# One block without barriers, a residual kept up to a constant per token, and three attention inputs turned before they are normalised

**Trace summary.** How to read it: one execution, slowest core, us unless ns; L and a number is a source line. 1 busy time by engine, 2 the same in 40 slices (tenths; PEclk the granted TensorE clock), 3 DMA queues, 4 the chain that set the end, 5 groups by cost and what they waited for, 6 DMA issues and landing times. The chain is left out here.

```text
span 361.7 us, 7638 instructions; the slowest of 8 cores (356.3 to 361.7 us)
## 1 busy us (share of the span) xinstructions
PE 302.3 (84%) x3090; PEld 203.1 (56%) x3090; DVE 197.2 (55%) x604; ACT 149.2 (41%) x260; POOL 15.6 (4%) x33
## 2 busy tenths in 40 slices
PE   0448987998989897999889798998987999898982
PEld 0236763654646554898655373654446777674561
DVE  3455987526365646112564627646757877734443
ACT  3324541372543264645326271342336773211442
POOL 2001210000000003000000000000021000100100
PEclk9999987999989999999999999999999999858998
DMA  7999996000000000000000000000000000000000
GB/s 180 297 330 330 333 327 242 2 2 0 2 2 1 2 2 0 2 1 0 2 2 2 1 0 2 0 2 2 2 0 4 2 4 0 5 4 0 2 0 15
DMA packets 2306, 19.01 MB, mean 53 GB/s; under 512 B 224, under 2 KB 992, under 8 KB 1376
## 3 DMA queue, kind: packets, MB, share of 16 engines
q1 hardware_dynamic: 2272, 18.53, 16.1%
HBM read 18.40 MB, written 0.13 MB: 51 GB/s over the span
## 5 line engine op out<-in xcount | busy, mean ns | idle before, releaser
L276 PE MATMUL PS<-masks 128*128 128x512 bf16 x222 | 59.5, 397 | 9.5 <-PEq L106 4.5
L276 PEld LDWEIGHTS PS<-masks 128*128 128x128 bf16 x222 | 20.3, 103 | 39.9 <-issue 10.8
L1158 ACT ACTIVATE big<-PS 128x1536 f32<-128x1536 f32 (+4 forms) x25 | 26.7, 1091 | 33.3 <-PE PS L1058 33.3
L135 ACT ACT_TABLE_LOAD x31 | 39.8, 1283 | 1.4 <-PEq L2363 0.7
L1024 PE MATMUL PS<-masks 128*128 128x256 bf16 (+1 forms) x128 | 24.4, 285 | 3.0 <-DVE qk L1176 1.5
L1172 DVE TENSOR_REDUCE turned<-PS 128x4 f32<-128x512 f32 (+2 forms) x24 | 20.3, 888 | 10.1 <-PE PS L1036 10.1
L444 ACT ACTIVATE sd<-mv 128x2 f32<-128x2 f32 x18 | 3.7, 204 | 45.4 <-DVE mv L371 36.2
L1024 PEld LDWEIGHTS PS<-masks 128*128 128x128 bf16 x128 | 11.2, 97 | 13.6 <-DVE qk L1176 5.5
L467 PE MATMUL PS<-w_first,R 128*128 128x128 f32 x26 | 6.7, 325 | 13.7 <-DVE R L403 11.0
L1351 ACT ACTIVATE big<-PS,w_l_attend 128x256 f32<-128x256 f32 x32 | 13.6, 478 | 10.5 <-PE PS L1317 10.5
L1058 PE MATMUL PS<-qk 32*128 32x128 f32 (+2 forms) x320 | 17.4, 331 | 0.0
(11 more groups left out here) (347 smaller groups left out, 563.6 us busy)
## 6 DMA issues: line engine op xcount, KB each, us to landing
w_l_up<-in_l_up SPq DMA_DIRECT2D x2, 2048.0 KB, 32.8
w_l_down<-in_l_down SPq DMA_DIRECT2D x2, 2048.0 KB, 38.7
w_l_experts<-in_l_experts SPq DMA_DIRECT2D x1, 3038.0 KB, 14.5
w_l<-in_l SPq DMA_DIRECT2D x1, 2993.5 KB, 54.5
w_l_attend<-in_l_attend SPq DMA_DIRECT2D x1, 1724.0 KB, 21.3
w_l_mixer<-in_l_mixer SPq DMA_DIRECT2D x1, 864.0 KB, 46.9
w_l_mixer<-in_l_mixer SPq DMA_DIRECT2D x1, 529.0 KB, 16.1
w_l_mixer<-in_l_mixer SPq DMA_DIRECT2D x1, 256.0 KB, 4.3
```

The costliest lines, as they stand in the source:

```text
L135: act.preload_act_table(func)
L276: pe.matmul(self.PS[:, bank, :], self.ident_bf[:], self.masks[:, 0:512].bitcast(BF16), start=True, stop=True)
L1158: act.activation(ex[g % 2][:, :, c0:c1], PS[:, base:base + 4, c0:c1], ACT.Exp, scale=scale).then_inc(exp_ready, 1)
```

**Old kernel.**

| | before |
|---|---|
| time, median of 3 | 362.26 us |
| profiled execution: its slowest core's span | 361.7 us (cores 356.3 to 361.7) |
| PE busy, matmuls | 302.3 us (84%), x3090 |
| PE weight loads busy | 203.1 us (56%) |
| DVE busy | 197.2 us (55%), x604 |
| ACT busy | 149.2 us (41%), x260 |
| POOL busy | 15.6 us (4%), x33 |
| dummies, line 276 | x222, 59.5 us |
| ACT table loads | x31, 39.8 us |
| mean granted TensorE clock, per die | 0.963 and 0.979 |

**Task.**

```python
def _layernorm(x, axis=-1, eps=1e-05):
    m = jnp.mean(x, axis=axis, keepdims=True)
    v = jnp.var(x, axis=axis, keepdims=True)
    return (x - m) / jnp.sqrt(v + eps)
...
    x = x + _layernorm(_L0_attn_ref(_layernorm(x, axis=-1), L0_attn_input_norm_w, L0_attn_a_log, L0_attn_c_out, L0_attn_d_skip, L0_attn_ff_norm_w, L0_attn_ff_fc_w, L0_attn_ff_proj_w), axis=-1)
```

```python
        def qk_norm(x):
            return x * jax.lax.rsqrt(jnp.mean(x * x, axis=-1, keepdims=True) + EPS)
```

**Patch.** The sections become stretches of one block, fourteen of them with three banks of 44 semaphores: there is no barrier, each engine signals that it has passed a stretch, SyncE clears the bank before it, and the engines wait for that clearing from the fourth stretch on. The output norms add the scaled value to the residual without subtracting its mean, so the residual is off by a constant per token; GpSimd puts it right ahead of the last experts, and the last norm subtracts as before. `turn_raw` transposes three attentions' inputs (global and local of layer 1, layer 2) as they are; the centring goes into the projection weights (`prepare`, with the matrix `centre`), the scale into the values and into the epsilon of the per-head norm. The tokens are loaded first and the masks third, and dummies are issued from the load on, with ten more during the scan. Blank lines are left out of the diff.

```diff
+NSIG, BANKS = 44, 3
+SPARE = 6
+WARM_START, WARM_SCAN = 2, 10
 WARM_STATS, WARM_VAR, WARM_SD, WARM_ADDED = 3, 2, 2, 6
 WARM_CHOOSE, WARM_PAIRS, WARM_SUMS, WARM_LEVEL = 6, 8, 3, 1
 WARM_WIDE, WARM_FINISH, WARM_SOFT, WARM_BACK = 3, 4, 3, 2
+WARM_RAW, WARM_PREPARE = 2, 2
...
+        bank = net.banks[turn % BANKS]
+        net.free_sems = list(bank)
+        kept = {sem.num for sem in net.banks[(turn - 1) % BANKS]} if turn else set()
+        net.done = {name: end for name, end in net.done.items() if end[0].num in kept or name in net.landed}
+        net.seen = {name: {num: count for num, count in seen.items() if num in kept or num in net.landed_nums}
+                    for name, seen in net.seen.items()}
+        net.done.update({g: (net.landed[g], 16) for g in self.groups})
         net.warm = net.warm | set(self.groups)
...
-        self.block.__exit__(*exc)
+        if turn >= BANKS:
+            wiped = turn - BANKS + 1
+            @net.block.tensor
+            def _(pe):
+                pe.wait_ge(net.wiped, wiped)
...
+    def close(self):
+        net, turn = self.net, self.turn
+        @net.block.tensor
+        def _(pe):
+            pe.sem_inc(net.passed["pe"], 1)
...
+        if turn:
+            @net.block.sync
+            def _(sp):
+                for name in ("pe", "act", "dve", "pool"):
+                    sp.wait_ge(net.passed[name], turn + 1)
+                old = net.banks[(turn - 1) % BANKS]
+                sp.sem_clear(range(old[0].num, old[-1].num + 1))
+                sp.sem_inc(net.wiped, 1)
...
-    order = ["l0_mixer", "l0_experts", "l1_mixer", "masks", *list(GROUPS)[4:]]
-    with net.stage("load", "x_landed cleared act_chain zeroed") as (block, x_landed, cleared, act_chain, zeroed):
...
-            sp.dma_start(net.packed["first"][:], net.w_dram["first"]).then_inc(net.landed["first"], 16)
             sp.dma_start(net.X[:], x_d).then_inc(x_landed, 16)
             for g in order:
...
+            net.ends["pool"] = (cleared, 3)
+            pool.wait_ge(net.landed["l1_mixer"], 16)
+            pool.tensor_scalar(net.scaled_centre[:], w["centre"][:], w["L1a_n1"][:, 0:1], None, ALU.mult).then_inc(scaled, 1)
+            net.scaled_centre_ready = (scaled, 1)
...
+        @block.tensor
+        def _(pe):
+            pe.wait_ge(net.landed["masks"], 16)
+            net.warm.add("masks")
+            net.keep_warm(pe, WARM_START)
...
-                last.then_inc(var_ready, 1)
+                aggregate(net, dve, chain, centre).then_inc(var_ready, 1)
                 sds += 1
                 if add_to is not None:
-                    dve.wait_ge(var_ready, s + 1)
-                    for t in range(NT):
-                        dve.tensor_scalar(tok[:, t, :], src[:, t, :], net.mv[:, t, 0:1], None, ALU.subtract).then_inc(tok_ready, 1)
-                    toks += NT
+                    if exact:
+                        dve.wait_ge(var_ready, s + 1)
+                        for t in range(NT):
+                            dve.tensor_scalar(tok[:, t, :], src[:, t, :], net.mv[:, t, 0:1], None, ALU.subtract).then_inc(tok_ready, 1)
+                        toks += NT
+                        dve.wait_ge(tok_ready, toks)
+                        src = tok
                     dve.wait_ge(sd_ready, sds)
-                    dve.wait_ge(tok_ready, toks)
                     chain.link(dve.reciprocal(net.rs[:], net.sd[:]))
                     for t in range(NT):
-                        ins = dve.scalar_tensor_tensor(out=add_to[:, t, :], in0=tok[:, t, :], scalar=net.rs[:, t, 0:1],
+                        ins = dve.scalar_tensor_tensor(out=add_to[:, t, :], in0=src[:, t, :], scalar=net.rs[:, t, 0:1],
                                                        in1=add_to[:, t, :], op0=ALU.mult, op1=ALU.add)
...
             load_table(net, act, ACT.Sqrt)
             net.after(act, "act")
-            sds = 0
+            sds = at = 0
+            if prepare:
+                act.wait_ge(prepared, 1)
+            for _, matrix, _ in prepare:
...
@@ -447,26 +523,134 @@
             if table is not None:
                 load_table(net, act, table)
+        if recentre is not None:
+            @block.gpsimd
+            def _(pool):
+                pool.wait_ge(tok_ready, NT)
+                for t in range(NT):
+                    pool.tensor_scalar(recentre[:, t, :], recentre[:, t, :], net.mv[:, t, 0:1], net.mean0[:, t, 0:1],
+                                       ALU.subtract, ALU.add).then_inc(centred, 1)
+                net.ends["pool"] = (centred, NT)
         if T is not None:
             @block.tensor
             def _(pe):
                 net.after(pe, "pe")
-                net.keep_warm(pe, WARM_STATS)
-                sds = toks = 0
+                at = 0
+                for by, matrix, ready in prepare:
+                    for sem, count in ready:
+                        pe.wait_ge(sem, count)
+                    ins = pe.matmul(PS[:, SPARE, at:at + matrix.shape[1]], by, matrix, start=True, stop=True, skip_group_check=True)
+                    at += matrix.shape[1]
+                if prepare:
...
+                if not prepare:
+                    net.keep_warm(pe, WARM_STATS)
+                sds = 0
...
                     net.keep_warm(pe, WARM_ADDED if add_to is not None else WARM_SD)
-                    if s < len(passes) - 1:
...
                 tok = net.R if tok is None or once is not None else tok
                 for t in range(NT):
...
-    net.half_turned = (T_ready, 1) if T is not None else None
...
...
+        net.need(*need)
+        stats_taken, net.stats_taken = net.stats_taken, False
+        source_ready = [(added, t + 1) for t in range(NT)] if steps else net.written_tiles
+        roots = 2 if once is not None else 1
+        @block.vector
+        def _(dve):
+            net.after(dve, "dve")
+            chain = Chain(dve, dve_chain)
+            for s, (y, _, _, _, _, _, add_to) in enumerate(steps):
+                if s or not stats_taken:
+                    for t in range(NT):
+                        last = dve.bn_stats(net.stats[:, t, :], y[:, t, :])
+                    chain.link(last)
+                aggregate(net, dve, chain, True).then_inc(var_ready, 1)
+                dve.wait_ge(sd_ready, s + 1)
+                chain.link(dve.reciprocal(net.rs[:], net.sd[:]))
+                for t in range(NT):
+                    dve.scalar_tensor_tensor(out=add_to[:, t, :], in0=y[:, t, :], scalar=net.rs[:, t, 0:1],
+                                             in1=add_to[:, t, :], op0=ALU.mult, op1=ALU.add).then_inc(added, 1)
+            if steps or not stats_taken:
+                for t in range(NT):
+                    if steps:
+                        dve.wait_ge(added, t + 1)
+                    last = dve.bn_stats(net.stats[:, t, :], src[:, t, :])
+                chain.link(last)
+            aggregate(net, dve, chain, kind == "ln").then_inc(var_ready, 1)
+            dve.wait_ge(sd_ready, len(steps) + roots)
+            if once is not None:
+                dve.reciprocal(net.rs_twice[:], net.sd_twice[:])
+            chain.link(dve.reciprocal(net.rs[:], net.sd[:]))
+            net.ends["dve"] = (dve_chain, chain.n)
+            net.rs_ready = (dve_chain, chain.n)
+        @block.tensor
+        def _(pe):
+            net.after(pe, "pe")
+            net.keep_warm(pe, WARM_STATS)
+            for s in range(len(steps)):
+                pe.wait_ge(var_ready, s + 1)
+                net.keep_warm(pe, WARM_VAR)
+                pe.wait_ge(sd_ready, s + 1)
+                net.keep_warm(pe, WARM_RAW)
+            for t in range(NT):
+                pe.wait_ge(*source_ready[t])
+                pe.transpose(PS[:, t, 0:P], src[:, t, :], net.w["ident"][:]).then_inc(turned, 1)
+            net.ends["pe"] = (turned, NT)
+        @block.scalar
+        def _(act):
+            load_table(net, act, ACT.Sqrt)
+            net.after(act, "act")
+            for s in range(len(steps)):
+                act.wait_ge(var_ready, s + 1)
+                act.activation(net.sd[:], net.mv[:, :, 1:2], ACT.Sqrt, bias=LN_EPS).then_inc(sd_ready, 1)
+            for t in range(NT):
+                act.wait_ge(turned, t + 1)
+                act.activation(T[:, t * P:(t + 1) * P], PS[:, t, 0:P], ACT.Identity,
+                               scale=1.0 if scale is None else scale).then_inc(T_ready, 1)
+            act.wait_ge(var_ready, len(steps) + 1)
+            if once is not None:
+                act.activation(net.sd_twice[:], net.mv[:, :, 1:2], ACT.Sqrt, scale=1.0 + RMS_EPS, bias=LN_EPS * RMS_EPS).then_inc(sd_ready, 1)
+            act.activation(net.sd[:], net.mv[:, :, 1:2], ACT.Sqrt, bias=eps_of(kind)).then_inc(sd_ready, 1)
+            net.ends["act"] = (sd_ready, len(steps) + roots)
+            if table is not None:
+                load_table(net, act, table)
+        net.T_ready = [(T_ready, t + 1) for t in range(NT)]
```

(148 more changed lines are left out.)

94 lines of the change are left out of this document (53 added, 41 removed).

**Effect.** The edit saved 2.8% of the run time.

The changed kernel took 353.28 us (median of 4 runs, 352.56 to 354.29) against 362.29 us, a ratio of 0.9721 with a 95% interval of 0.968 to 0.9762. That is 9.0 us less; forecast were 11.3 us, and the range held the time.

The account below looks back on a forecast made before the run. The prediction took the kernel to be bound by a chain across engines, TensorE waiting for VectorE and ScalarE at nearly every norm. Terms summed to 12.7 us off (349.6 us); with overlap 11.3 us, 351.0 us, range 346 to 356.5 us.

Parts of the forecast that it names:

- Barriers: Seven boundaries like the one inside layer 1, where VectorE stood 0.39 us, go: 2.7 us off.
- the signals: Signals and waits at the fourteen stretches that replace the barriers, estimated to cost about 0.5 us.
- Mean subtraction: At seven output norms the reciprocal can start about 0.2 to 0.3 us earlier: some 1.8 us off.
- Raw turns: Local attention's U to first projection takes 2.66 us, about 0.9 us stays: 1.75 us a turn, 5.2 us for three.
- what is added: Epsilon column, two value copies in place of one, and two `prepare` steps may give back 1 us.
- The clock at the start: With dummies from the load on, early matmuls run at the later pace: about 3.5 us off, an estimate.
- The clock at boundaries: After layer 1's barrier the clock is 0.57 for 3.8 us; without the idle gap about 1 us returns in all.
- the rival by which the low clock would spread: Clock falls to 0.57 inside attentions, seven stretches up to 1.6 us each, 11.4 us: 364 us; slower overall 0.04.
- The discount: Gains partly overlap, as a dummy queue or square root can end last: 11.3 us taken instead of 12.7 us.

**Why the forecast held, and which steps of it did not.**

**The main cause.** The kernel was bound by a chain across engines, and the change cut pieces out of that chain: behind the scan, up to the last addition, the stages of the shortest cores went from 338.9 to 327.2 us, while start and scan together got 2.7 us longer. Turning three inputs before they are normalised and dropping the barriers are the two largest pieces. With the early turns alone undone, the stages that hold it took 3.7 us more (of which 0.4 us are uncertain, as a low clock reaches into the global attention). The barriers were worth about 2.2 us by the three stages in which nothing but the barrier differs between before and after (0.31 + 0.27 + 0.54 us for three of six), or 3.0 us when they were put back into the changed kernel, and another 0.5 us at the store. Loading the masks early and issuing dummies from the load on is worth about 2 us (1.3 to 2.5 us, by the run that takes both back), and the dropped subtraction of the mean 2.2 us, of which the recentring took back 1.0 us. These and 0.4 us or more behind the issue of the store come to 10 to 11 us, the stages to 10.0 us (11.7 - 2.7 + 0.5 + 0.5). The measured 9.0 us are less, which was not traced further; the slowest core differs from execution to execution by its stretches at a low clock: the stage of the first GELU experts takes 34.2 us on a core at a granted clock of 1.00 and 35.8 us on one with such a stretch.

**Barriers, forecast 2.7 us less 0.5 us for the signals.** The size was right: a boundary was worth 0.3 to 0.5 us, with the store 2.7 us in all. Put back into the changed kernel, a barrier cost more, 0.39 to 0.76 us. The signals and waits of the fourteen stretches can't be seen in the stages that hold nothing else: the first attention block of layer 1 takes 28.90 us before and after.

**Mean subtraction, forecast 1.8 us.** Right, and a little low. With the raw turns undone, the seven output norms show it alone: the residual add and the statistics behind it fell from 2.24 to 1.97 us in five of them and by 0.4 us in the two whose source is PSUM, 2.2 us. What the forecast missed is the price of putting the residual right again: GpSimd needs 1.58 us for the two tiles, and as every engine waited for all that the stage before had left, the gate matmuls stood 1.44 us. That made the last experts 1.03 us longer; with only the last norm waiting, they went back from 22.10 to 21.05 us. The Trainium skill, "Trainium Architecture — The Big Picture", the table of the five engines, has GpSimd at half VectorE's speed for streaming elementwise work. The trace shows more of a difference for this pair: 1.58 us against 0.60 us for VectorE's subtraction and scaling of the same two tiles.

**Raw turns, forecast 5.2 us, less 1 us for what is added.** The mechanism was right, the size of one term was not. Against a run with the raw turns undone, layer 2 gave 1.85 us, as forecast (1.75 us each). The global attention gave 1.8 us in that comparison, but 1.4 us between before and after where the clock is full, and the local attention only 0.87 us. I had left a transpose, a copy and the waits, 0.9 us; the trace shows 1.89 us, because TensorE waits for the statistics and then runs three dummies before it turns an input that has been ready for 1.07 us. The prepared weights cost 0.8 us, near the 1 us forecast for everything added.

**The clock at the start, forecast 3.5 us.** This step failed. The return was there: the feed-forward part and the experts of layer 0 gained 4.0 us from running at the later pace. The price was left out. The dummies that bring the clock up run at the low pace themselves, 0.43 us each, and TensorE takes its work in order, so they hold back whatever is issued behind them: the scaled tokens were there at about 7.2 us, and the first transposes started at 8.81 us. Without the nine ahead of these, the ten of the scan did the same to the next transposes, from 10.1 to 11.48 us. The other part of the price is the order of the loads: with the tokens first, the constants land later (first used at 4.54 us instead of 3.60 us on the cores shown), and the table load that stands ahead of the first square root is bound to them, so the root came 1.0 us later behind the statistics. Together the scan's stage went from 7.12 to 9.91 us; without any early dummies and with the old order it was 7.12 us again. The net is about 2 us.

**The clock at boundaries, forecast 1 us.** This step failed as well. I had taken a granted clock of 0.57 for 3.8 us behind one barrier for the barrier's work. Without barriers the low clock is still there: behind the experts of layer 0 on all 8 cores in both kernels, and in 18 and 19 of the 168 stretches looked at. With the barriers back there were 17 and 20 in two such runs. The mean granted clock of the 8 cores is 0.971 before and 0.976 after, so neither this return nor the rival by which the low clock would spread came. The two levels seen here, dummies 0.43 us apart at the low pace and ten in 2.33 us, 0.216 us apart, at the full one, are those that the Trainium skill, "TensorE: Matmul & The Clock Gate", in "Wait — 56ns, not 53.3ns?", states for 512 columns: 426.7 ns and 215.7 ns. The trace agrees with both. What TensorE did before the fall behind the experts of layer 0 stands in the traces: it was busy for 1.15 and 1.42 us of 3.4 us at the full clock, on two cores, while VectorE added up the experts, and in the kernel before the fall, at 54.8 us at the latest, comes ahead of the end of the barrier at 57.99 us. So the quiet time lies inside the experts and not at the barrier. No run fills it to test that, and it is not the whole rule: on core 2 of the changed kernel the clock fell at 266.3 us behind 3.4 us in which TensorE was busy throughout.

**The discount.** The terms summed to 12.7 us and I took 11.3 us for overlap. No run shows that overlap. What was missing were two prices that the forecast left out, 1.0 us of recentring and 2.7 us at the start, the 1 us of the clock at boundaries, and 0.9 us of the local attention; against them stand the signals, which cost nothing that shows, and a return at the start and from the mean that was larger than forecast. That the discount came near what the prices took, and the range held the time, was luck in that part.

**What to carry to other kernels.**

Dummies that raise TensorE's clock stand in the queue of the work they are meant to speed up: issue them where nothing becomes ready before they are done at the low pace, and put ready transposes ahead of them. A side job handed to an idle engine is free only if nobody waits for it; look for blanket waits on "all that the last stage left". Before a low clock is put down to a wait next to it, see whether it is on all cores, whether it is there without the wait, and what TensorE did before the clock fell.

**What the runs showed of the hardware that was not expected.**

- A granted clock of 1.00 in a row can also mean that none was recorded. In the kernel before, core 2's row for 5 to 30 us says 1.00, while a pair of 256-column matmuls takes 1.06 to 1.20 us up to about 30 us and 0.59 us behind that; the first clock record of the 8 cores stands at 28.1 to 31.9 us there, and at 9.1 to 11.8 us in the changed kernel. So at the start the pace of the matmuls tells the clock, and the rows do not.
- A barrier in front of which SyncE clears 44 semaphores cost 0.60 to 0.94 us on the chain, one behind which it clears them 0.39 to 0.76 us, and one of the kernel before 0.27 to 0.54 us.
- From 44 to 55 us the four cores of one die had a granted clock of 0.81 in the kernel before, and the other four 0.99 to 1.00. The changed kernel's cores show no such stretch there.
- The stages repeat to 0.02 us across the 8 cores and across chips where the clock is 1.00 (28.90 to 28.91 us in three kernels), so that an effect of 0.3 us can be read where the times scatter by 2 us and more.
